# Cross attention on eight cores: the sum of key tiles 6 and 7 moves to tile 6 and is split over two steps

### What is the reference?

```python
q = hidden_state @ Wq + bq                 # [4, 1024, 1024], 32 heads of 32
k = encoder_hidden_state @ Wk + bk         # 8 key heads, 4 query heads to each
v = encoder_hidden_state @ Wv + bv
scores = einsum('bkgld,bksd->bkgls', q, k) / sqrt(32) + mask
attn = softmax(scores, axis=-1)
out = einsum('bkgls,bksd->bkgld', attn, v) @ Wo + bo
x = out + hidden_state
return (x - mean(x)) * rsqrt(var(x) + 1e-6) * gamma + beta
```

### What does the change do?

VectorE's sum of tiles 6 and 7 goes into tile 6 instead of tile 7. It is made in two pieces of 1024 columns (heads 0 and 1, then 2 and 3). The first piece is now issued in step 7 of the same round, behind the second row maximum of the step (or at its end where there are fewer than two rows); the second at the beginning of step 0 of the next round. Before, both pieces stood at the beginning of step 0 (the second in step 1 in round 6). The pieces now wait for their exponentials and for the product of tile 6 with v, not for the product of tile 7. GpSimd's sixth add goes to tile 6, and each of its two pieces waits for its own piece of the pair instead of both for both. ScalarE's write of tile 6 in the next round now waits for the sum over the partitions, and that of tile 7 for the pair.

```diff
-PAIR_AT, TURN_AT, WIDE_AT = 0, 5, 6
+TURN_AT, WIDE_AT = 5, 6
...
-        sum_parts = lambda x: (ST - 1,) if ADDS[x] > CHAINS[x] else (ST - 1, *range(CHAINS[x] + 1, ST - 2), CHAINS[x])
+        sum_parts = lambda x: (ST - 2,) if ADDS[x] > CHAINS[x] else (ST - 2, *range(CHAINS[x] + 1, ST - 2), CHAINS[x])
...
-                    elif s == ST - 2:
+                    elif s == ST - 1:
                         act.wait_ge(pair_added, 2 * x)
                     else:
                         act.wait_ge(sums_done, x)
...
-            def add(tile, to):
+            def add(tile, to, paired=None):
 
                 for i in range(ADD_PIECES):
+                    if paired is not None:
+                        pool.wait_ge(pair_added, 2 * paired + i + 1)
...
-                    pool.wait_ge(pair_added, 2 * (x + 1))
                     pool.wait_ge(key_added, ADD_PIECES * (added(x) + chain))
-                    add(chain, ST - 1)
+                    add(chain, ST - 2, x)
...
                 cols = slice(half * L, (half + 1) * L)
-                if half == 0:
-                    dve.wait_ge(pv_done, ST * (x + 1))
-                nc.vector.tensor_tensor(flat(ST - 1)[:, cols], flat(ST - 2)[:, cols], flat(ST - 1)[:, cols], ALU.add).then_inc(pair_added, 1)
+                dve.wait_ge(exp_done, EXPS * x + HEADS * (ST - 1) + 2 * (half + 1))
+                dve.wait_ge(pv_done, ST * x + ST - 1)
+                nc.vector.tensor_tensor(flat(ST - 2)[:, cols], flat(ST - 2)[:, cols], flat(ST - 1)[:, cols], ALU.add).then_inc(pair_added, 1)
...
-                        for half in range(2):
-                            if x > 0 and s == PAIR_AT + (half if x == LAST - 1 else 0):
-                                add_pair(x - 1, half)
+                        if s == 0 and x > 0:
+                            add_pair(x - 1, 1)
                         for n, (ahead_x, r) in enumerate(ahead(x, s)):
                             maximum(ahead_x, r)
                             if n == 0 and s == SPLIT_AT[x] and x > 0:
                                 split_o(x - 1)
+                            if n == 1 and s == ST - 1:
+                                add_pair(x, 0)
+                        if s == ST - 1 and x < LAST and len(ahead(x, s)) < 2:
+                            add_pair(x, 0)
```

### What does the profiler show before the change?

One profiled execution on the slowest core, in us unless ns is written; L12 is line 12 of the kernel. 1 busy time (PEld: TensorE's weight loads), 2 busy tenths in 40 slices (PEclk: granted clock), 3 DMA queues, 4 the chain that ended last, 5 costly groups with the idle time before them and its releaser, 6 DMA issues.

```text
span 379.5 us, 5142 instructions; the slowest of 8 cores (375.9 to 379.5 us)
## 1 busy us (share of the span) xinstructions
PE 355.5 (94%) x1826; PEld 217.9 (57%) x1826; DVE 298.3 (79%) x432; ACT 204.7 (54%) x364; POOL 226.2 (60%) x93
## 2 busy tenths in 40 slices
PE   1979999989999999999999999999999999999992
PEld 1858899865456446546645554654444333478881
DVE  2577569985959997997899799797896449994974
ACT  3476584225666665566556666466665887530000
POOL 0000520000998999799799889979969949950000
PEclk9999999999999999999999999999999999999998
DMA  6999586400400320130031021003493320000121
GB/s 177 289 308 299 181 217 165 108 3 4 124 16 0 78 65 3 33 105 3 1 88 54 2 50 37 0 9 76 142 342 128 139 86 2 0 0 2 55 111 55
DMA packets 15740, 33.72 MB, mean 89 GB/s; under 512 B 3296, under 2 KB 4832, under 8 KB 15456
## 3 DMA queue, kind: packets, MB, share of 16 engines
q1 hardware_dynamic: 15712, 33.38, 29.3%
HBM read 22.75 MB, written 2.10 MB: 65 GB/s over the span
## 4 chain that ended last, share of the span: by engine, by line
PE 68%; DVE 18%; issue 7%; DMA 3%; SPq 3%; ACT 1%; DVEq 0%
PE sc_q L420 14%; PE sc_k L474 13%; PE out_misc L485 11%; PE out_misc L379 7%; DVE junk L835 7%; DMA x_raw<-xT 3%; PE sc_k L445 3%; PE out_misc L445 3%; PE sc_q L565 3%; PE out_misc L565 3%; PE sc_k L565 3%; PE sc_k L379 2%; PE sc_q L394 2%; DVE wo_hi L885 1%; DVE probs L876 1%
## 5 line engine op out<-in xcount | busy, mean ns | idle before, releaser
L759 POOL TENSOR_TENSOR probs<-probs 128x1024 f32<-128x1024 f32 x84 | 206.8, 2482 | 69.1 <-PE out_misc L485 53.9
L686 ACT ACTIVATE probs<-sc_k 128x512 f32<-128x512 f32 x236 | 128.3, 597 | 79.7 <-PE sc_k L474 79.3
L835 DVE CUSTOM_DVE_ANT_0 junk<-sc_q,mask_q 128x1024 bf16<-128x1024 f32 x122 | 145.1, 1218 | 31.1 <-PE sc_q L420 28.2
L474 PE MATMUL sc_k<-q_stack,k_stack 98*128 98x512 f32 x236 | 84.3, 433 | 1.0 <-ACT probs L686 1.0
L420 PE MATMUL sc_q<-k_stack,q_stack 96*128 96x512 f32 x256 | 77.6, 402 | 5.3 <-DVE row_max L835 3.5
L474 PEld LDWEIGHTS sc_k<-q_stack,k_stack 98*128 98x128 f32 x236 | 39.8, 189 | 61.3 <-ACT probs L686 54.4
L485 PE MATMUL out_misc<-probs,v_sb 128*32 128x512 f32 x512 | 68.2, 604 | 0.1
L420 PEld LDWEIGHTS sc_q<-k_stack,q_stack 96*128 96x128 f32 x256 | 45.3, 188 | 20.9 <-DVE row_max L835 8.9
L752 POOL MEMSET k_stack<- 2x8192 f32 x1 | 6.9, 6943 | 42.0 <-DVE wv_lo L813 42.0
L876 DVE TENSOR_TENSOR probs<-probs 128x1024 f32<-128x1024 f32 x14 | 26.7, 1942 | 5.0 <-PE out_misc L485 5.0
L485 PEld LDWEIGHTS out_misc<-probs,v_sb 128*32 128x32 f32 x512 | 10.1, 107 | 20.3 <-issue 19.6
(11 more groups left out here) (110 smaller groups left out, 472.4 us busy)
## 6 DMA issues: line engine op xcount, KB each, us to landing
ctx_raw<-ctxT SPq DMA_DIRECT2D x16, 256.0 KB, 8.7
wq_raw<-wq SPq DMA_DIRECT2D x8, 512.0 KB, 3.6
q_stack<-q_out_hi SPq DMA_DIRECT2D x64, 64.0 KB, 2.0
wo_raw<-wo SPq DMA_DIRECT2D x8, 512.0 KB, 9.4
x_raw<-xT SPq DMA_DIRECT2D x4, 512.0 KB, 11.8
mask_q<-mask SPq DMA_DIRECT2D x4, 512.0 KB, 9.1
q_stack<-q_out_lo SPq DMA_DIRECT2D x32, 64.0 KB, 2.0
x_res<-x_rows SPq DMA_DIRECT2D x1, 2048.0 KB, 9.6
```

The source lines that it names most:

```text
L474: nc.tensor.matmul(k_bank(x, s, h), k_stack[0:R, x, s * P:(s + 1) * P], q_stack[x % 3][0:R, h], start=True, stop=True).then_inc(k_scored, 1)
L686: nc.scalar.activation(probs[:, s, h], k_bank(x, s, h), ACT.Exp).then_inc(exp_done, 1)
L759: nc.gpsimd.tensor_tensor(flat(to)[:, cols], flat(tile)[:, cols], flat(to)[:, cols], ALU.add).then_inc(key_added, 1)
L835: nc.vector.tensor_tensor_reduce(out=(early_junk if early and r % 2 else junk[r % 2])[:], in0=sc_q[r % 2][:], in1=mask_q[:, t], scale=1.0, ...
```

### How long did it take before?

| | |
|---|---|
| time, median of 3 | 382.3 us (381.74 to 382.66) |
| the profiled execution | 381.27 us, span 379.5 us on its slowest core |
| PE (TensorE matmul) busy | 355.5 us, 94% |
| DVE (VectorE) busy | 298.3 us, 79% |
| POOL (GpSimd) busy | 226.2 us, 60% |
| ACT (ScalarE) busy | 204.7 us, 54% |
| granted TensorE clock | 0.993 to 0.997 on the eight cores |

### Did it help?

Change in run time: +0.39%.

| | before | after |
|---|---|---|
| time, median of 20 runs each | 381.86 us (381.45 to 382.66) | 383.23 us (382.44 to 385.19) |
| ratio after to before | | 1.0039, 95% interval 1.0031 to 1.0047 |
| L474, first to last matmul of the rounds | 238.0 to 238.1 us on all cores | 238.3 to 238.5 us on seven cores, 239.8 us on core 0 |
| POOL busy | 226.2 us | 234.5 us |

The kernel is slower by 0.39%, 1.4 to 1.5 us. The execution that was profiled after took 384.07 us.

The account below looks back on a forecast made before the run. It took TensorE (PE) to bound the rounds, with 3.4 us of waits, and charged a likely 0.3 us at each of five meetings, 1.5 us in all, predicting 383.5 us, from 381.0 to 387.5.

Parts of the forecast that it names:

- TensorE bounds the rounds: Rounds, 100 to 300 us: TensorE waits only 3.4 us in all, keeps its order and matmuls, so little can be won.
- the third maximum of step 7: Step 7, behind the first piece: TensorE's next rows need only maxima two rows back, so the earlier piece itself costs nothing.
- the last meeting: Last meeting of rounds: VectorE starts the pair earlier while TensorE is busy, so it brings nothing.
- contention at five meetings: Meetings with a sixth GpSimd add: adds over both pieces, pair 4 to 6 us; 0 to 2, likely 0.3 us each, 1.5 in all.
- the way to the other side: Rounds: GpSimd, up to 2.29 us ahead, stops overlapping VectorE's other work; part of TensorE's 3.4 us waits goes: 380.8 us; faster 0.27.
- the second piece "still" stands ahead of step 0's maximum: Where rounds meet: first piece between step 7's second and third maxima, second still ahead of step 0's; no size of its own.
- DVE's total is equal: VectorE's work where rounds meet: the total stays equal if each piece keeps its length, 3.91 us for the two together before.

### Why the time came out as predicted, for another reason

**The main cause.** The pieces of a pair are made where two rounds meet; the sixth of these meetings is that of rounds 5 and 6. The kernel became 0.37 to 0.39% slower mainly because in round 6 both pieces of the pair now stand ahead of step 0's row maximum on VectorE; before, the second piece stood behind it, in step 1. On core 3 this maximum starts 3.18 us later than in the kernel before, while the last maximum that is undisturbed by the meeting was 0.11 us late, and TensorE, which may not write the second row of step 1 before it, waits 1.29 us. This meeting costs 1.55 us on a core that keeps its clock. With this one piece put back to step 1 the kernel took 382.3 us against 382.8 us of the kernel before, ratio 0.9982, and the meeting cost 0.01 us. With this one piece moved in the kernel before, and nothing else, it took 385.72 us against 381.8 us, ratio 1.0096, and the meeting cost 1.89 us.

**What was right.** The prediction said 383.5 us, from 381.0 to 387.5 us, and the time is 383.23 us. It said that TensorE bounds the rounds, that its order and work stay, and that the change reaches the time by row maxima that come later. The wait list shows that for the rounds: waits for row maxima rose from 1.9 to 3.0 us. It also said that the third maximum of step 7, now behind the first piece, costs nothing by its lateness. It comes 1.3 to 2.4 us later at the first six meetings and TensorE does not wait for it. That the last meeting, of rounds 6 and 7, brings nothing holds too: the lateness stays within 0.02 us there.

**The step that failed: contention at five meetings.** The prediction let GpSimd's adds lie over both pieces, made the pair 4 to 6 us long instead of the 3.91 us of one meeting, and charged 0.3 us to each of the five meetings where GpSimd makes a sixth add, +1.5 us in all. Measured, these meetings bring 1.0 to 1.2 us. Both pieces are covered by GpSimd's adds at all five, as it said, and still the pair is not longer. On core 3 it took 4.76, 4.17, 3.96, 4.16 and 3.96 us before and takes 4.75, 3.91, 3.73, 3.78 and 3.61 us now.

What counts is when a piece starts. In six profiles (both kernels twice, and the two kernels in which only the second piece's place was changed), on all eight cores, each of the 496 pieces that met an add of GpSimd took what was left of that add plus 1.08 to 1.09 us, and each of the 176 that met none took 1.21 to 1.23 us. Before, at the second to fifth meeting, the first piece started with 1.67 to 1.88 us of GpSimd's add left and took 2.75 to 2.96 us, and the second, with GpSimd waiting, 1.21 us. Now the first piece, one maximum earlier, starts with 0.25 to 0.56 us left and takes 1.33 to 1.64 us, and the second 2.27 us. GpSimd pays as well: an add takes 2.39 us alone and 3.3 to 3.4 us behind a piece, 2.57 instead of 2.46 us on average between 100 and 300 us on core 3. But its waiting for the pair, 10.3 us, went away, and it isn't what TensorE waits for. The Trainium skill, page "SBUF — State Buffer", section "SBUF: two separate sides", says that a VectorE operation with two SBUF inputs and a GpSimd operation that reads SBUF take a shared pair of ports as an exclusive lock, whoever starts first for the whole instruction, while the other blocks. The trace agrees: the pieces last as long as the rest of GpSimd's add and about one free add more.

**What the five meetings bring.** With a shorter pair, step 0's maximum comes 0.25 to 0.38 us earlier against the pace at four of the five. TensorE's step 1 took 5.21, 5.02, 5.22 and 5.02 us in rounds 2 to 5 on core 3 and takes 4.94, 4.90, 4.90 and 4.90 us now, 0.8 us in all; in round 1, whose pair was as long as before, it is the same. The waits for the turned maxima, in step 5, fell from 1.5 to 1.2 us. Together that is 1.1 of the 1.2 us. This is of the kind that the prediction named as the way to the other side, fewer waits of TensorE, but for another reason than GpSimd running ahead.

**The step that was missing: the sixth meeting.** The prediction wrote that the second piece "still" stands ahead of step 0's maximum and that DVE's total is equal. For round 6 the first is false: the old placement had a case of its own there (`half if x == LAST - 1`), which the change drops. Two more things make this meeting different, as the trace shows; no run changed them. There is no projection of q between the rows, 1.38 us of matmuls in each step at the others, so TensorE comes to its rows sooner; and VectorE had no reserve, as the kernel before shows with a wait of 1.0 us in the step ahead of it, its longest for a row maximum.

The contention that the prediction looked for at the other meetings has a share here. Both pieces met GpSimd's adds, and the pair took 4.59 us where it had taken 3.58 us. TensorE was ready for the second row of step 1 at 279.80 us, and the maximum started at 279.81 us and took 1.21 us. With both pieces at 1.21 us it would have started 2.2 us earlier, in time. That is an estimate from these rows: no run had both pieces ahead of the maximum without GpSimd's adds over them. That the place matters is shown by the runs; that it would cost anything without the contention is not.

So the sum had +1.5 us from the wrong meetings, against -1.2 and +1.55 us measured. From the 382.3 us measured before, +1.5 us gives 383.8 us, not 383.5 us. The total agrees with the forecast by chance.

**Why the time moved by more than +0.3 us.** The rounds take 238.3 to 238.5 us against 238.0 to 238.1 us on most cores, +0.3 us, but the time rose by 1.4 to 1.7 us. A second term stood in no sum: between its last reciprocal and the last scaling, unchanged code, VectorE is idle for 0.38 us in both profiles of the changed kernel, on all eight cores. It is idle there too in the two kernels made from it, with one piece or both of the sixth meeting put back, and not in the kernel before, profiled twice, nor in the two made from that (0.04 us). It lies on the path to the end, since only this scaling and the store of the result are left. Why it is there is open. Rounds and end make +0.7 us of the 0.85 us by which the median span grew on one chip.

The rest, up to the 1.4 to 1.7 us, is in the slowest core, whose time is the kernel's. Two things make a core the slowest, and only the second is new with the change. The first is a late start: in both profiled executions of the changed kernel the slowest core (382.3 and 381.8 us) was the one that began its rounds last, at 86.2 and 85.8 us, and its clock did not fall later. The second is the longer wait, which sometimes costs a core its clock. In the first profile after, core 0 was at a mean granted clock of 0.63 for the four microseconds behind the wait, its rounds took 239.8 us, 1.4 us more than its neighbours', and it was the second slowest, at 382.1 us. With both pieces at step 0 in the kernel before, where the wait is 1.6 us, five of eight cores fell to the lower level and lost 1.5 to 3.1 us more. In the 32 cores profiled without the longer wait no clock fell there. The Trainium skill, page "TensorE: Matmul & The Clock Gate", section "What's actually happening", has the clock set by how busy the engine has been lately, and looked at in a rhythm that does not start with the kernel, so that the same kernel differs from run to run. The traces agree with the first: the fall comes only behind the longer stall. They fit the second, with a fall on one core of eight in one execution of the changed kernel and on none in another, but do not tell it from other causes of chance.

How much of the slowest core's 1.4 to 1.7 us is clock is not shown. On one chip 14 of the changed kernel's 56 spans were over 381.0 us, and 2 of the kernel before's 192. But a shift of all spans by 0.85 us alone brings more of them over such a mark, and the mean clock of the 14, 0.983 against 0.986, can be low by the start as well as by the wait.

**What was no cause.** In the first two traces the rounds of the changed kernel began 2.0 us later on average, after a granted clock of 0.81 to 0.98 between 10 and 40 us and on two cores up to 50 us, where the kernel before had 1.00. Profiled again on another chip, the kernel before had 0.87 there as well and its rounds began at 82.7 to 85.0 us, against 83.0 to 85.8 us for the changed kernel. This difference belongs to the executions and not to the change.

### What carries over to other kernels?

When a change replaces a rule for "where", look for the cases that the old rule treated apart, and cost each place by its own reserve: here six meetings of rounds looked alike, and the one whose second piece had stood elsewhere, and which has no filler matmuls, decided. Where an engine works at two buffers' distance, ask for each inserted piece which result stands behind it and who is next to need it; the same piece is free behind the maximum and cost 1.5 to 1.9 us ahead of it. Where two engines hold each other up, ask how much of the other's instruction is left when yours starts, and not only whether they overlap: with more overlap in all, the pair here got shorter at four meetings and longer at one. And compare two traces by how late each of a sequence of like instructions is, core by core, before explaining a span: a gain of 1.2 us and a loss of 1.55 us cancelled in it. Compare the end of the traces too, where unchanged code can take another time.

### What did the runs show of the hardware?

- A wait of TensorE of only 1.3 to 1.6 us, some 8 us behind one of 1.0 us, is followed on some cores by a fall to the lower clock: 1 of 16 cores with 1.3 us, 7 of 16 with 1.6 us, none of 32 with the wait of 1.0 us alone. The mean of the lowest four microseconds is 0.50 on one core and 0.57 to 0.71 on the others, and 1.4 to 3.1 us are lost. A short new wait can thus cost twice its length on the slowest core.
- A VectorE add of 128x1024 float32 with both operands in SBUF takes 1.21 us alone, and beside GpSimd's adds the rest of the running add plus 1.08 us, 1.32 to 3.41 us here. GpSimd's add of the same size takes 2.39 us alone and 3.3 to 3.4 us behind such a piece. The row maxima, which read PSUM and SBUF, take 1.20 to 1.23 us throughout.
- Executions and chips differ by some 2 us in when the rounds begin, with the clock granted in the first 50 us, and so do the cores of one execution, so single spans of one profile are no measure of a change of 1 us.
- VectorE was idle for 0.38 us between the same two unchanged instructions at the end on all 32 cores of the four profiles of the changed kernel and of the two made from it, and for 0.04 us on all 32 cores of the four profiles of the kernel before and of the two made from that. The cause is open.
